# Four-layer kernel on one core: layer 0 in another order on VectorE and TensorE, the first projection without its wait for the small constants, one table for logarithm and exponential

**Profiler page.** The page is one execution under the profiler, slowest core; times in us unless marked ns, Lnnn a source line. Parts: engine busy times, 40 slices in busy tenths (PEclk is TensorE's granted clock), DMA queues, the critical chain, the costliest instruction groups (busy, mean ns, idle before and its releaser), DMA issues.

```text
span 818.1 us, 12659 instructions
## 1 busy us (share of the span) xinstructions
PE 702.2 (86%) x4303; PEld 456.0 (56%) x4303; DVE 420.7 (51%) x950; ACT 378.1 (46%) x864; POOL 183.5 (22%) x189
## 2 busy tenths in 40 slices
PE   4769797989699899975896799899897996899896
PEld 1558352479676567744673564455665773554453
DVE  1732662356235534546633855756538324856754
ACT  5401556463266462563345834344457355743332
POOL 2000028004446101753310620000107311600000
PEclk9857688999799999997998999999999998999999
DMA  8700003036545221100000000000000000000000
GB/s 315 266 0 1 0 11 119 13 91 189 164 127 149 68 71 45 44 17 1 2 1 1 1 1 0 14 1 0 14 1 2 2 2 0 2 0 1 14 1 13
DMA packets 24237, 36.05 MB, mean 44 GB/s; under 512 B 2856, under 2 KB 14992, under 8 KB 23664
## 3 DMA queue, kind: packets, MB, share of 16 engines
q1 hardware_dynamic: 21200, 28.04, 10.5%
q0 software_dynamic: 2976, 7.21, 3.1%
HBM read 26.00 MB, written 9.18 MB: 43 GB/s over the span
## 4 chain that ended last, share of the span: by engine, by line
PE 66%; DVE 12%; ACT 9%; issue 6%; POOL 5%; DMA 1%; DVEq 0%; ACTq 0%; SPq 0%; POOLq 0%
PE bank L546 62%; ACT arena L1116 5%; POOL arena L2397 2%; POOL slots_in L2331 2%; ACT L1116 2%; POOL arena L2405 1%; DVE bank L2114 1%; DVE arena L2117 1%; PE bank L891 1%; ACT rs L1116 1%; PE bank L982 1%; PE bank L841 1%; DMA x<-in_x 1%; DVE arena L2246 1%; ACT sq L1116 0%
## 5 line engine op out<-in xcount | busy, mean ns | idle before, releaser
L1116 ACT ACTIVATE arena<-bank 128x512 f32<-128x512 f32 (+7 forms) x238 | 134.1, 567 | 208.8 <-PE bank L546 96.6
L546 PE MATMUL bank<-arena 128*64 128x128 f32 (+7 forms) x1088 | 140.1, 338 | 14.7 <-DVE arena L1727 10.9
L546 PE MATMUL bank<-arena,w 128*128 128x512 f32 (+2 forms) x272 | 130.0, 600 | 12.3 <-ACT arena L1116 8.9
L546 PEld LDWEIGHTS bank<-arena 128*64 128x64 f32 (+4 forms) x1088 | 100.5, 176 | 56.1 <-issue 20.5
L1116 ACT ACTIVATE arena<-bank,arena 128x128 f32<-128x128 f32 (+1 forms) x244 | 87.6, 386 | 93.3 <-PE bank L546 50.5
L546 PE MATMUL bank<-arena,work 128*128 128x128 f32 x624 | 92.7, 285 | 5.9 <-DVE arena L2004 4.0
L546 PE MATMUL bank<-xn_b,w 128*128 128x512 f32 (+1 forms) x192 | 91.4, 600 | 3.1 <-DVE arena L2246 3.1
L546 PEld LDWEIGHTS bank<-arena,work 128*128 128x128 f32 x624 | 81.5, 197 | 17.1 <-issue 15.3
L546 PEld LDWEIGHTS bank<-arena,w 128*128 128x128 f32 (+1 forms) x272 | 48.0, 199 | 53.2 <-issue 32.4
L2331 POOL DMA_INDIRECT slots_in<-arena x32 | 33.4, 1044 | 121.1 <-ACT arena L1116 112.1
L546 PEld LDWEIGHTS bank<-xn_b,w 128*128 128x128 f32 (+1 forms) x192 | 35.1, 191 | 41.7 <-issue 29.3
(11 more groups left out here) (211 smaller groups left out, 953.4 us busy)
## 6 DMA issues: line engine op xcount, KB each, us to landing
work<-in_ew SPq DMA_DIRECT2D x46, 256.0 KB, 3.1
slots_in<-work SPq DMA_DIRECT2D x2, 1472.0 KB, 18.7
arena<-slots_in SPq DMA_DIRECT2D x10, 256.0 KB, 3.7
slots_out<-arena POOLq DMA_DIRECT2D x10, 256.0 KB, 2.9
w_ew<-in_ew SPq DMA_DIRECT2D x1, 2048.0 KB, 12.8
w<-in_p SPq DMA_DIRECT2D x1, 1840.5 KB, 10.2
w<-in_p SPq DMA_DIRECT2D x1, 1297.0 KB, 10.7
w<-in_p SPq DMA_DIRECT2D x1, 1092.0 KB
```

The source lines that it names most:

```text
L546: return nc.tensor.matmul(o, lhsT, rhs, start=start, stop=stop, skip_group_check=True)
L1116: return nc.scalar.activation(o, i, f, bias=bias, scale=scale, **kw)
```

**Old kernel.**

| what | value |
|---|---|
| device time, median of 3 runs | 823.3 us (817.22 to 826.32) |
| profiled execution: its own time | not listed apart from its span |
| profiled execution: span | 818.1 us |
| TensorE (PE) busy | 702.2 us, 86% of the span |
| VectorE (DVE) busy | 420.7 us, 51% |
| ScalarE (ACT) busy | 378.1 us, 46% |
| chain that ended last, by engine | PE 66%, DVE 12%, ACT 9%, issue 6%, POOL 5% |
| mean granted TensorE clock | 0.925 |

**Task.**

```python
xn = layernorm(x)
# attention with a memory: linear attention, elu(.)+1 as feature map, 32 features
q, k, v = xn @ w_q.T, xn @ w_k.T, xn @ w_v.T
sigma_q, sigma_k = elu_plus_one(q), elu_plus_one(k)
numerator   = sigma_q . cumsum(sigma_k x v)            # causal
denominator = clip(sigma_q . cumsum(sigma_k), EPS)
memory_output = (sigma_q @ memory) / clip(sigma_q @ memory_norm, EPS)
g = sigmoid(gate)
s = (g * memory_output + (1 - g) * numerator / denominator) @ w_o.T
# gated dense part: weights of the best two of 7 gates, normalised over the two; every
# expert shares W_expert, and a capacity drops rows
f = xn @ W_shared.T + w * (xn @ W_expert.T) + bias
x = x + s * silu(f)
```

**Patch.** On ScalarE one table set that has both logarithm and exponential is loaded at the start, and the logarithms and exponentials of the four pieces alternate, where four logarithms stood ahead of four exponentials. TensorE no longer waits for the constants ahead of the first projection, and ScalarE waits for them one step later; the small product "mb" takes a bank of the quick ring. On TensorE the dense part ("ff") of each round comes behind the numerators ("num0"). On VectorE the state sums come ahead of the gate arithmetic, and the sums, the masked scores ("att") and the gates are rounds of their own.

```diff
 # TensorE, layer0: the block moves behind num0, with its own yield
-                    pe.wait_ge(*at("ysc", g))
-                    ff = fresh("slow", "ff", 0, g)
-                    mm(ff[:], W0["wsh"], xg, stop=False)
-                    ...
-                    i.then_inc(*step("ff", 0, g))
-                    yield
                     o = fresh("quick", "num0", g)
                     pe.wait_ge(*at("att0", g))
                     pe.wait_ge(*at("state", g))
 ...
                     i.then_inc(*step("num0", g))
+                    yield
+                    pe.wait_ge(*at("ysc", g))
+                    ff = fresh("slow", "ff", 0, g)
+                    mm(ff[:], W0["wsh"], xg, stop=False)
+                    ...
+                    i.then_inc(*step("ff", 0, g))
                     yield
 # TensorE, ahead of layer 0
                 pe.wait_ge(ready["first"], 16 * 5)
                 now[1] = 0
-                mm(fresh("slow", "mb")[0:ST, 0:2], mean[:, 0:ST], w1b[:, 4:6]).then_inc(*step("mb"))
-                pe.wait_ge(*at_of(0, "consts"))
+                mm(fresh("quick", "mb")[0:ST, 0:2], mean[:, 0:ST], w1b[:, 4:6]).then_inc(*step("mb"))
                 staggered(layer0, now)
 # ScalarE, norm0
+                    nc.scalar.preload_act_table_set("natural_log_exp_and_others")
                     ...
-                    (four Ln, then four Exp)
+                    logs0(0, 0)
+                    logs0(0, 1)
+                    powers0(0, 0)
+                    logs0(1, 0)
+                    powers0(0, 1)
+                    logs0(1, 1)
+                    powers0(1, 0)
+                    powers0(1, 1)
                     ...
-                    act.wait_ge(*at_of(0, "consts"))
 # ScalarE, layer0
                     fn(ek[:, n], ek[:, n], ACT.Exp, scale=-1.0).then_inc(*step("ek", g))
                     yield
+                    act.wait_ge(*at_of(0, "consts"))
                     after(("kvg0", g))
 # VectorE, layer0: the gate block (gexp ... ysc) moves behind att0
                         *step("gdiff", g))
                     yield
-                    after(("gexp", g))
-                    ...
-                    reached[("y0", g, "read")] = reached[("ysc", g)]
-                    yield
                     for c in range(C):
                         ...                                     # state sums
                     reached[("kv0", g, "read")] = reached[("state", g)]
+                    yield
                     after(("a0", g))
                     ...                                         # masked scores
                     reached[("a0", g, "read")] = reached[("att0", g)]
+                    yield
+                    after(("gexp", g))
+                    ...
+                    reached[("y0", g, "read")] = reached[("ysc", g)]
                     yield
                     after(("num0", g))
```

More of the change, by code:

```diff
@@ L587, in layer0 @@
                     yield
-                    pe.wait_ge(*at("ysc", g))
-                    ff = fresh("slow", "ff", 0, g)
-                    mm(ff[:], W0["wsh"], xg, stop=False)
-                    for c in range(C):
-                        i = mm(ff[:, cs(c)], ysc[:, n, c], ident[:], start=False, stop=c == C - 1)
-                    i.then_inc(*step("ff", 0, g))
-                    yield
                     o = fresh("quick", "num0", g)
@@ L603, in layer0 @@
                     i.then_inc(*step("num0", g))
+                    yield
+                    pe.wait_ge(*at("ysc", g))
+                    ff = fresh("slow", "ff", 0, g)
+                    mm(ff[:], W0["wsh"], xg, stop=False)
+                    for c in range(C):
+                        i = mm(ff[:, cs(c)], ysc[:, n, c], ident[:], start=False, stop=c == C - 1)
+                    i.then_inc(*step("ff", 0, g))
                     yield
@@ L1162, in norm0, with logs0, powers0 @@
                             square(0, g)
-                    for n in range(B):
+                    def logs0(n, g):
                         now[1] = n
[L1165 to L1168, removed]
+                        act.wait_ge(*at("var", 0, g))
+                        fn(rs0[n][:, g], psum("var", 0, g)[:], ACT.Ln, bias=EPS).then_inc(*step("var", 0, g, "read"))
+                    def powers0(n, g):
                         now[1] = n
-                        for g in range(G):
-                            act.wait_ge(*at("var", 0, g, "read"))
-                            fn(rs0[n][:, g], rs0[n][:, g], ACT.Exp, scale=-0.5).then_inc(*step("rs", 0, g))
+                        act.wait_ge(*at("var", 0, g, "read"))
+                        fn(rs0[n][:, g], rs0[n][:, g], ACT.Exp, scale=-0.5).then_inc(*step("rs", 0, g))
+                    logs0(0, 0)
[6 more added lines that the diff above has]
+                    powers0(1, 1)
+                    now[1] = 0
                     act.wait_ge(ready["first"], 16 * 5)
@@ L1709, in layer0 @@
                     yield
+                    for c in range(C):
+                        k = g * C + c
+                        after(("kv0", g), *([("state", g - 1)] if g and not c else []))
+                        v.tensor_tensor(state[:, j, k + 1, 0], state[:, j, k, 0],
+                                        psum("kv0", g)[0:DM, c * 64:c * 64 + DM + 1], ALU.add).then_inc(*step("state", g))
+                    reached[("kv0", g, "read")] = reached[("state", g)]
+                    yield
+                    after(("a0", g))
+                    v.tensor_tensor(att[:, n], psum("a0", g)[:].rearrange("p (c k) -> p c k", k=P),
+                                    causal[:].rearrange("p (a k) -> p a k", a=1).to_broadcast([P, C, P]),
+                                    ALU.mult).then_inc(*step("att0", g))
+                    reached[("a0", g, "read")] = reached[("att0", g)]
+                    yield
                     after(("gexp", g))
```

**Predicted.** The order of waits, with no engine full, was taken to bound layer 0. The terms 6.5 + 6 + 5 + 4 - 3 gave 18.5 us, up to 28 with a fast clock; 23 was taken, so 800 us, range 790 to 811.

**After the run.** The edit saved 2.4% of the run time.

The changed kernel takes 800.91 us (799.01 to 801.38), the kernel before 820.49 us on the same count of runs: a ratio of 0.9755, 95% interval 0.9712 to 0.9798, or 20 us less. The profiled execution took 801.22 us at a span of 799.4 us.

A forecast was written before the change was run, and what follows sets the result against it.

The forecast's parts named there:

- The start: Layer 0's first projection, at 22.15 us, would begin at about 15 us; some 6.5 us saved past ScalarE and VectorE.
- The scores: Layer 0's scores would save 6 us of waiting for state sums and 5 us of waiting for masks.
- the wait: Layer 0's scores wait 5.89 us for state sums behind VectorE's gate chains; with all sums first, 6 us go.
- the alternation: Each later group of layer 0's scores waits for the previous mask; 8.3 us would replace 13.2, saving 5 us.
- The clock's price on the numerators: Layer 0's 64 numerators, no longer behind the dense layer, may all run at clock 0.50: 16 us, 1.5 us more.
- a slow dense part: Layer 0's dense layer, now behind the numerators on TensorE, would start slow and cost another 1.5 us.
- The end: Gating of layer 0's dense pieces no longer waits for numerators; 4 of 9 us before the first addition go.
- time saved in layer 0 reaches the end one for one: The rest of the kernel stands behind layer 0's result, so time saved there should shorten the whole equally.
- The 23 that was taken: Total saving in us chosen for the forecast, between the terms' sum of 18.5 and 28 with a fast clock.
- The forecast other side: Longer 32-row matmuls hold the clock at 0.50 through the dense layer and layer 1's routing; saving eaten, 825 us.

**Why the prediction was right.**

The kernel went from 820.49 to 800.91 us; 800 us was forecast, in a range of 790 to 811. The main cause is the order on VectorE in layer 0: the matmuls of the scores no longer wait for the gate arithmetic, nor each piece's scores for the mask of the piece before. From the first state product to the end of the scores TensorE took 6.0 us after the change and 21.0 before. Two kernels that differ in VectorE's order alone, both with the new start and with the dense part ahead of the numerators, took 814.08 us with the old order and 801.56 with the new one, 12.5 us less. With the new order on both engines and the old start the kernel took 808.65 us.

**The start was forecast at 6.5 us less and measured 6.9** (to the first state product). It needed both halves: with the wait for the constants put back into the changed kernel 4.3 us of it went, with the two tables put back 4.0. Either makes TensorE pause for 3.2 to 4.4 us before the first projection, and the granted clock then stands at 0.50 for 6 to 7 us. The Trainium skill, "ScalarE: Activation LUTs", section "Table sets: the hidden batching unit", says that one set has both logarithm and exponential; the trace agrees: no load stands between the logarithm at 12.91 us and the exponential at 14.26. The section "What ACT_TABLE_LOAD costs" there gives about 2.66 us for a switch, drain included; here the load at 76.04 us took 1.28 us and the next activation began at 77.34, 0.02 us behind it, and the measurement decides.

**The scores were forecast at 11 us less (6 for the wait, 5 for the alternation) and measured 15.** The pauses were read rightly: before, TensorE stood still for 5.89 us ahead of the first group and for 1.70, 1.57 and 1.70 ahead of the others, 10.9 in all, and after the change for none; with the masks alone put back in step with the sums the kernel took 808.2 us. The other 4 us are the clock: the forecast carried over 2.07 us a group, the duration at clock 0.50, and behind unbroken work the scores of the changed kernel ran mostly at 1.00 and took 1.0 us a group.

**The clock's price on the numerators was forecast at 1.5 us and measured 3.6.** Before, about 33 of 64 ran at 1.00 in 5.4 us, right behind the dense part; after the change all ran at 0.50, in 18.7 us. The forecast took its rate from a short window (12 matmuls in 3 us, 16 us in all) and was low by 2.7. It also set this against 14.52 us for 61 matmuls, from a row that ends with its window at 80 us; all 64 took 15.1, up to 81.0 us. By its own rate the price would have been 0.9 us. The other 1.5 us, a slow dense part, did not come: 9.4 us before and 9.3 after, as the dense part before began slow as well.

**The end was forecast at 4 us less and measured 3.5, but it did not pay by itself.** From the end of the numerators to the first addition there were 8.1 us, and not the 9 of the forecast, for the reason just given. VectorE worked through 81.3 to 89.1 us without a break there, so the gating was what the addition waited for, as forecast; but the transposes also ran faster after the change, 1.9 us at clock 1.00 in place of 3.5 at 0.50, and the two parts were not measured apart. With the dense part put back ahead of the numerators the kernel took 801.56 us, no difference that can be measured: the gating came later, but the numerators took 15.6 us in place of 18.7. This move, which the forecast counted as a gain with a smaller price, was close to neutral.

**That time saved in layer 0 reaches the end one for one held to within 3.3 us.** Layer 0 was 22.0 us shorter, the profiled spans 18.7. The rest of the kernel, in windows of TensorE, of the kernel before:

```profile
93.75:818.10 724.35, 633.15 (x4017) 0.95 0.11 33
```

and after:

```profile
71.97:799.40 727.43, 636.70 (x4017) 0.95 0.11 33
```

The same 4,017 matmuls took 3.55 us more in sum, and the rest 3.1 us more. It need not be a cost of the change: with Tanh's table loaded earlier the rest, unchanged, took 723.8 us and its matmuls 632.16, and over the eleven profiled kernels that leave it unchanged it took 723.8 to 728.5 us. That the clock falls at other places when the rest begins at another time would explain this; no run tried it by itself.

So the mechanism was right, and the closeness of the number is in part luck. The terms gave 18.5 us; 4 more on the scores, 2 less on the numerators and a dense part that was not slower (1.5) make the 22.0 of layer 0, of which 3.3 were lost behind it. The 23 that was taken allowed for a fast clock, which came for the scores and not for the numerators. The gain, 19.6 us, was 3.4 short of it, and the forecast met the time only because it started from 823.3 us, the first median of the kernel before, which beside the changed one took 820.49. The forecast other side, a clock held low through the dense part and layer 1's routing, did not occur: the dense part took 9.3 us.

**What to carry to other kernels.**

When several pieces go through the same chain on two engines in turn, put the short step that the other engine waits for into a round of its own ahead of long side work, and give each hand-over its own round: here one `yield` between sums and masks was worth 7 us. Price a stage at the clock that it will have in its new place, not at the clock of the old row. Where logarithm and exponential alternate on the chain of waits, ask for the set that has both: in the later layers this brought the changed kernel from 800.91 to 787.3 us and the kernel before from 819.7 to 811.48, though only about 4 us of the first are loads that left the chain.

**What the runs showed of the hardware.**

TensorE's granted clock fell while TensorE was busy without a pause: from 34.8 to 53.4 us it was busy 18.60 of 18.60 us and ran at 0.50 (1.2 GHz), with matmuls of 32 rows and narrow results. The Trainium skill, "TensorE: Matmul & The Clock Gate", section "Part 1: The HAM clock gate (the "warmup" mystery)", names idleness for the lower level; here the clock fell with no idle time. That the kind of work is the cause fits the runs, but no run changed it alone. Dense pieces of 2.7 to 3.7 us between the numerators brought the clock to 1.00 for one short stretch only, with no gain in time (800.35 us).
